# Attention: the values product with the values stationary in four 32-column groups of the array

**Profiler page.** One profiled execution on the slowest core, in us unless ns is written; L12 is line 12 of the kernel. 1 busy time (PEld: TensorE's weight loads), 2 busy tenths in 40 slices (PEclk: granted clock), 3 DMA queues, 4 the chain that ended last, 5 costly groups with the idle time before them and its releaser, 6 DMA issues.

```text
span 87.3 us, 1364 instructions; the slowest of 8 cores (84.9 to 87.3 us)
## 1 busy us (share of the span) xinstructions
PE 73.1 (84%) x395; PEld 57.6 (66%) x397; DVE 57.7 (66%) x148; ACT 46.2 (53%) x106; POOL 56.5 (65%) x47
## 2 busy tenths in 40 slices
PE   4965699999999996999008999999999999999900
PEld 1352536999998553886006778888998988887800
DVE  4346666977954124104999978777789999999440
ACT  2401869999960131404393938899594444343200
POOL 6003898097799019485519299999999999950030
PEclk9999957999998589999975569999999999999996
DMA  1978999989999999999999997797800000000001
GB/s 12 208 210 274 279 285 327 366 240 248 335 297 284 360 353 262 319 369 329 284 294 316 360 343 262 275 155 251 312 8 0 0 0 11 0 0 0 0 0 60
DMA packets 7208, 18.09 MB, mean 207 GB/s; under 512 B 1042, under 2 KB 1954, under 8 KB 7202
## 3 DMA queue, kind: packets, MB, share of 16 engines
q1 hardware_dynamic: 6914, 17.80, 66.1%
q10 hardware_dynamic: 288, 0.22, 1.1%
HBM read 17.88 MB, written 0.13 MB: 206 GB/s over the span
## 4 chain that ended last, share of the span: by engine, by line
PE 45%; DMA 21%; ACT 12%; DVE 8%; issue 6%; POOL 3%; POOLq 1%; SPq 0%; DVEq 0%
PE bank L389 20%; DMA w_up<-in_w_up 15%; PE bank L426 15%; ACT probs L502 8%; DMA w_q<-in_w_q 6%; PE bank L409 5%; ACT up_hi L461 3%; POOL up_lo L802 3%; PE bank L339 1%; PE bank L315 1%; DVE bank L682 1%; DVE neg_max L622 1%; PE bank L449 1%; PE bank L447 1%; ACT parts L475 1%
## 5 line engine op out<-in xcount | busy, mean ns | idle before, releaser
L802 POOL TENSOR_TENSOR up_lo<-w_up,up_hi 128x1024 fp32r<-128x1024 f32 x16 | 38.0, 2378 | 9.5 <-ACT up_hi L461 9.2
L461 ACT ACTIVATE up_hi<-w_up 128x1024 fp32r<-128x1024 f32 x15 | 16.2, 1082 | 8.5 <-DMA w_up<-in_w_up 8.4
L819 POOL TENSOR_TENSOR dn_lo<-w_dn,dn_hi 128x512 fp32r<-128x512 f32 x11 | 14.1, 1289 | 1.8 <-ACT dn_hi L552 1.8
L389 PE MATMUL bank<-up_hi,zT_hi 128*128 128x512 f32 x32 | 11.6, 446 | 0.3 <-ACT zT_hi L516 0.3
L389 PE MATMUL bank<-up_hi,zT_lo 128*128 128x512 f32 x32 | 10.5, 411 | 0.0
L389 PE MATMUL bank<-up_lo,zT_hi 128*128 128x512 f32 x32 | 10.4, 407 | 0.0
L502 ACT ACTIVATE probs<-bank,neg_max 128x128 f32<-128x128 f32 x32 | 9.1, 478 | 0.8 <-DVE neg_max L622 0.8
L552 ACT ACTIVATE dn_hi<-w_dn 128x512 fp32r<-128x512 f32 x11 | 6.9, 624 | 4.5 <-PE bank L426 4.4
L304 PE MATMUL bank<-warm 128*128 128x512 bf16 x23 | 8.1, 484 | 1.2 <-DVE warm L577 1.2
L746 DVE SCALAR_TENSOR_TENSOR hid<-up,scores,bank 128x256 f32<-128x256 f32 x16 | 7.6, 474 | 1.8 <-ACT bank L534 1.8
L282 PEld LDWEIGHTS bank<-v_one,probs_t 128*128 128x128 f32 x64 | 8.2, 192 | 0.3
(11 more groups left out here) (114 smaller groups left out, 126.1 us busy)
## 6 DMA issues: line engine op xcount, KB each, us to landing
w_up<-in_w_up SPq DMA_DIRECT2D x16, 512.0 KB, 9.7
w_dn<-in_w_dn SPq DMA_DIRECT2D x16, 256.0 KB, 10.6
bias<-in_gu_b SPq DMA_DIRECT2D x8, 512.0 KB, 12.4
w_q<-in_w_q SPq DMA_DIRECT2D x1, 256.0 KB, 4.9
w_o<-in_w_o SPq DMA_DIRECT2D x1, 256.0 KB, 9.3
xT<-in_x_t SPq DMA_DIRECT2D x1, 192.0 KB, 3.1
kv_tab<-in_kv_tab ACTq DMA_DIRECT2D x1, 152.5 KB, 3.3
x_own<-in_x_own SPq DMA_DIRECT2D x1, 128.0 KB, 9.5
```

The lines of the kernel that those rows point to most:

```text
L389: m = pe.matmul(b[:, :], zt[:, c, :], w[k][:, c, :], start=i == 0 and c == 0, stop=i == 2 and c == CC - 1)
L461: act.activation(up_hi[e % SPLIT][:, :, :], w_up[e % RAW][:, :, :], ACT.Copy).then_inc(s["up_hi_ready"], 1)
L802: pool.tensor_tensor(up_lo[e % SPLIT][:, :, :], w_up[e % RAW][:, :, :], up_hi[e % SPLIT][:, :, :].bitcast(F32), ALU.subtract).then_inc(s[" ...
L819: pool.tensor_tensor(dn_lo[e % DN_RING][:, :, :], w_dn[e][:, :, :], dn_hi[e % DN_RING][:, :, :].bitcast(F32), ALU.subtract).then_inc(s["dn ...
```

**Timings so far.**

- time, median of 3 runs: 89.58 us (89.26 to 98.6)
- the profiled execution: 89.45 us, span 87.3 us on core 0; the eight cores 84.9 to 87.3 us
- TensorE matmuls busy: 73.1 us, 84% of the span
- VectorE, GpSimd, ScalarE busy: 57.7, 56.5, 46.2 us
- L282 values product: weight loads 8.2 us x64, matmuls 7.6 us x64
- share of the chain that ended last: PE 45%, DMA 21%, ACT 12%, DVE 8%
- granted clock, mean of cores 0 to 7: 0.913, 0.98, 0.925, 0.95, 0.98, 0.94, 0.932, 0.946

**Computes.**

```python
# attention: 32 heads, 8 kv heads, head size 8, window 64; T = 1024, C = 256
q = (x @ wq).reshape(b, t, 32, 8); k, v = (x @ wk), (x @ wv)   # 8 kv heads each
q = q * cos + _rotate_half(q) * sin
k = k * cos + _rotate_half(k) * sin
k = jnp.repeat(k, 4, axis=2); v = jnp.repeat(v, 4, axis=2)
scores = jnp.einsum('bqhd,bkhd->bhqk', q, k) * scale
scores = jnp.where((ki <= qi) & (qi - ki <= 64), scores, -jnp.inf)
attn = jax.nn.softmax(scores, axis=-1)
out = jnp.einsum('bhqk,bkhd->bqhd', attn, v).reshape(b, t, 256)
x = _layernorm(x + out @ wo)
# experts: 16, of which the router picks 4 for each token; H = D = 256
logits = x @ router_weight.T + router_bias
top_val, top_idx = jax.lax.top_k(logits, 4); top_val = softmax(top_val)
gate_up = jnp.einsum('th,ehd->etd', x, gate_up_proj) + gate_up_proj_bias[:, None, :]
glu = gate * jax.nn.sigmoid(gate * 1.702)          # gate and up are clipped at 7
out = jnp.einsum('etd,edh->eth', (up + 1.0) * glu, down_proj) + down_proj_bias[:, None, :]
out = (out * router_scores.T[:, :, None]).sum(axis=0)
return _layernorm(x + out)
```

**Change tried.** The values become the stationary operand and the probabilities stream. For head `g` of a tile the values stand in a slot of 32 columns, of which eight hold the values and the rest are zero, and the product goes to column group `g` of the array and rows `32g` to `32g + 31` of the result. The slots are laid out so that tile `t` of a query block fills rows `8t` to `8t + 7` of each group: the products of the four tiles add up in one region of PSUM, which then holds the transposed result. A second set of four products with ones in place of values gives the sums in the same layout. The rows of `wo` are reordered on the host to match. The result's transpose, its copy and two of the matmuls on dummy data go; the division writes `o_t` directly. ScalarE writes the values to the slots in four copies rather than two, GpSimd clears the slots.

```diff
--- before.py
+++ after.py
@@ -36,8 +36,8 @@
 QK_HEADS = HEADS + 2 * KV
 SCORE_TILES = HALVES * QT * PAIRS
 S_RING, P_RING = 3, 3
-HEAD_COLS = DH + 1
-O_COLS = PAIRS * KV * HEAD_COLS
+TILES = PAIRS * HALVES
+SLOT = GRP * FEAT + DH
 HIGH_AT, HIGH_TAIL = (2, 4, 6), 2
 BIAS_GROUP, BIAS_AFTER = 2, 4
 RAW = 4
@@ -140,12 +140,12 @@
         band = sb("band", [P, P], F32, until_z)
         mask1 = sb("mask1", [P, GRP, P], BF16, until_z)
         k_t = sb("k_t", [P, KV, KEYS], F32R, until_z)
-        v_one = sb("v_one", [P, QT, KV, HEAD_COLS], F32, until_z)
+        v_slots = sb("v_slots", [P, QT, TILES * SLOT], F32, until_z)
+        one_slots = sb("one_slots", [P, TILES * (FEAT + DH)], F32, until_z)
         neg_max = sb("neg_max", [P, SCORE_TILES, GRP], F32, until_z)
         probs = [sb(f"probs{i}", [P, GRP, P], F32, until_z) for i in range(P_RING)]
         probs_t = [sb(f"probs_t{i}", [P, GRP, P], F32, until_z) for i in range(P_RING)]
-        den_inv = sb("den_inv", [P, QT, PAIRS * KV], F32, until_z)
-        o_norm = sb("o_norm", [P, QT, PAIRS * KV, DH], F32, until_z)
+        den_inv = sb("den_inv", [P, QT, P], F32, until_z)
         o_t = sb("o_t", [P, 2, P], F32, until_z)
         until_z.close()
         gate = [sb(f"gate{i}", [P, D]) for i in range(2)]
@@ -170,7 +170,6 @@
         q_rows = b_q[:, 0:C].rearrange("p (w h d) -> p w h d", w=1, d=DH)
         b_pt = bank[6:8]
         b_o = bank[1:3]
-        b_ot = bank[3]
         b_proj, b_z, b_z2, b_logits, b_scores = bank[4], bank[6], bank[7], bank[1], bank[5]
         b_gu = [bank[2], bank[3], bank[6], bank[7]]
         b_ht = bank[0:2]
@@ -182,7 +181,7 @@
             "kv_done", "q_done", "k_terms", "k_scaled", "q_scaled", "k_roped", "q_terms", "q_roped", "q_hi_ready", "k_hi_ready", "k_lo_ready", "q_lo_ready",
             "k_transposed", "q_transposed", "k_t_act", "k_t_dve", "q_t_act", "q_t_dve", "v_ready",
             "s_done", "max_done", "exp_done", "probs_transposed", "p_t_ready", "pv_done",
-            "den_ready", "o_norm_ready", "o_transposed", "o_t_ready", "proj_done",
+            "den_ready", "o_t_ready", "proj_done", "slots_zero", "slots_ready",
             "stats_ready", "mean_var_ready", "var_eps_ready", "rstd_ready", "z_ready", "z_transposed",
             "zT_hi_ready", "zT_lo_ready", "zT_ready", "logits_done", "logits_ready",
             "top_val_ready", "top_idx_ready", "top_idx_f_ready", "top_rel_ready", "top_exp_ready", "top_sum_ready",
@@ -274,21 +273,18 @@
 
             def values(n):
 
-                h, qt, pp = tile_of(n)
+                qt, t = n // TILES, n % TILES
                 pe.wait_ge(s["p_t_ready"], n + 1)
                 for g in range(GRP):
-                    kv = h * GRP + g
-                    at = (pp * KV + kv) * HEAD_COLS
-                    m = pe.matmul(b_o[qt][:, at:at + HEAD_COLS], probs_t[n % P_RING][:, g, :], v_one[:, qt, kv, :], start=True, stop=True)
+                    rows = slice(g * FEAT, (g + 1) * FEAT)
+                    at = t * GRP * FEAT + g * FEAT
+                    pe.matmul(b_o[qt][rows, 0:P], v_slots[:, qt, at:at + FEAT], probs_t[n % P_RING][:, g, :],
+                              start=t == 0, stop=False, tile_position=(0, g * FEAT))
+                for g in range(GRP):
+                    rows = slice(g * FEAT, (g + 1) * FEAT)
+                    m = pe.matmul(b_o[qt][rows, P:2 * P], one_slots[:, t * FEAT:(t + 1) * FEAT], probs_t[n % P_RING][:, g, :],
+                                  start=False, stop=t == TILES - 1, tile_position=(0, g * FEAT))
                 m.then_inc(s["pv_done"], 1)
-
-            def transpose_result(qt):
-
-                pe.wait_ge(s["o_norm_ready"], qt + 1)
-                if qt:
-                    pe.wait_ge(s["o_t_ready"], qt)
-                pe.transpose(b_ot[:, qt * P:(qt + 1) * P], o_norm[:, qt, :, :].rearrange("p h d -> p (h d)"), ident
-                             ).then_inc(s["o_transposed"], 1)
 
             def out_proj():
 
@@ -347,20 +343,17 @@
             keep_warm(WARM_MAX, bank[1])
 
             pe.wait_ge(s["v_ready"], 2)
+            pe.wait_ge(s["slots_ready"], 1)
             for n in range(SCORE_TILES):
                 transpose_probs(n)
                 if n + S_RING < SCORE_TILES:
                     scores_of(n + S_RING)
                 if n >= 1:
                     values(n - 1)
-            transpose_result(0)
-            keep_warm(WARM_LAST, b_pt[0])
             values(SCORE_TILES - 1)
 
             pe.wait_ge(s["x_own_in"], 16)
             pe.matmul(b_proj[:, 0:C], ident, x_own[:, :], start=True, stop=False)
-            keep_warm(1, b_pt[0])
-            transpose_result(1)
             keep_warm(WARM_RESULT, b_pt[0])
             out_proj()
             keep_warm(WARM_NORM, b_pt[0])
@@ -477,8 +470,13 @@
                            ).then_inc(s["q_hi_ready"], 1)
 
             act.wait_ge(s["k_lo_ready"], 1)
+            act.wait_ge(s["slots_zero"], 2)
             for w in range(QT):
-                act.activation(v_one[:, w, :, 0:DH], v_rows[:, 1 - w, :, :], ACT.Copy).then_inc(s["v_ready"], 1)
+                own_slots = v_slots[:, w, :].rearrange("p (r h x) -> p r h x", r=PAIRS, h=HALVES)[:, :, :, 0:GRP * FEAT].rearrange(
+                    "p r h (g c) -> p r h g c", g=GRP)[:, :, :, :, 0:DH]
+                for r in range(PAIRS):
+                    m = act.activation(own_slots[:, r, :, :, :], v_rows[:, 1 - w, :, :].rearrange("p (h g) d -> p h g d", h=HALVES), ACT.Copy)
+                m.then_inc(s["v_ready"], 1)
 
             act.wait_ge(s["k_zero"], 1)
             act.wait_ge(s["k_transposed"], 1)
@@ -631,18 +629,11 @@
 
             def normalise(qt):
 
-                dve.wait_ge(s["pv_done"], SCORE_TILES // QT * (qt + 1))
-                o = b_o[qt][:, 0:O_COLS].rearrange("p (h d) -> p h d", d=HEAD_COLS)
-                dve.reciprocal(den_inv[:, qt, :], o[:, :, DH]).then_inc(s["den_ready"], 1)
+                dve.wait_ge(s["pv_done"], TILES * (qt + 1))
+                dve.reciprocal(den_inv[:, qt, :], b_o[qt][:, P:2 * P]).then_inc(s["den_ready"], 1)
                 dve.wait_ge(s["den_ready"], qt + 1)
-                dve.tensor_tensor(o_norm[:, qt, :, :], o[:, :, 0:DH],
-                                  den_inv[:, qt, :].rearrange("p (h o) -> p h o", o=1).broadcast_to([P, PAIRS * KV, DH]), ALU.mult
-                                  ).then_inc(s["o_norm_ready"], 1)
-
-            def copy_result(qt):
-                dve.wait_ge(s["o_transposed"], qt + 1)
-                dve.tensor_copy(o_t[:, :, qt * Q:(qt + 1) * Q], b_ot[:, qt * P:(qt + 1) * P].rearrange("p (r q) -> p r q", r=2)
-                               ).then_inc(s["o_t_ready"], 1)
+                dve.tensor_tensor(o_t[:, :, qt * Q:(qt + 1) * Q], b_o[qt][:, 0:P].rearrange("p (r q) -> p r q", r=2),
+                                  den_inv[:, qt, :].rearrange("p (r q) -> p r q", r=2), ALU.mult).then_inc(s["o_t_ready"], 1)
 
             for n in range(S_RING):
                 row_max(n)
@@ -652,9 +643,7 @@
                     row_max(n + S_RING)
                 if n == SCORE_TILES // QT:
                     normalise(0)
-            copy_result(0)
             normalise(1)
-            copy_result(1)
 
             def layer_norm(x, st, mv, rs, to, names):
                 stats_ready, mv_ready, rstd_ready, ready = (s[n] for n in names)
@@ -774,9 +763,12 @@
             pool.memset(ident, 0.0).then_inc(s["eye_zero"], 1)
             pool.memset(c_eps, EPS)
             pool.memset(c_minus_half, -0.5)
-            pool.memset(v_one[:, :, :, DH:HEAD_COLS], 1.0)
+            pool.memset(v_slots[:, :, :], 0.0).then_inc(s["slots_zero"], 1)
+            pool.memset(one_slots[:, :], 0.0).then_inc(s["slots_zero"], 1)
             pool.memset(parts[:, :, ROW_PAD:FEAT].bitcast(F32), 0.0).then_inc(s["pool_zero"], 1)
 
+            pool.wait_ge(s["slots_zero"], 2)
+            pool.memset(one_slots[:, :].rearrange("p (t x) -> p t x", t=TILES)[:, :, 0:DH], 1.0).then_inc(s["slots_ready"], 1)
             pool.wait_ge(s["pool_zero"], 1)
             pool.memset(parts[:, 0:HEADS, ROW_PAD:ROW_PAD + 1].bitcast(F32), 1.0).then_inc(s["pool_presets"], 1)
             pool.wait_ge(s["eye_zero"], 1)
@@ -842,7 +834,7 @@
     wq = np.asarray(L0_attn_wq).reshape(C, HALVES, GRP, REP, DH).transpose(0, 1, 3, 2, 4).reshape(C, C)
     wk, wv = np.asarray(L0_attn_wk), np.asarray(L0_attn_wv)
 
-    wo = np.asarray(L0_attn_wo).reshape(HALVES, GRP, PAIRS, 2, DH, C).transpose(3, 2, 0, 1, 4, 5)
+    wo = np.asarray(L0_attn_wo).reshape(HALVES, GRP, PAIRS, 2, DH, C).transpose(3, 1, 2, 0, 4, 5)
     wo = wo.reshape(2, P, C)
     gu = np.asarray(L0_ffn_gate_up_proj).reshape(E, C, D, 2).transpose(0, 1, 3, 2).reshape(E, C, 2 * D)
     gub = np.asarray(L0_ffn_gate_up_proj_bias).reshape(E, D, 2).transpose(0, 2, 1).reshape(1, E, 2 * D)
```

**After the run.** New time over old: 1.0155, so slower.

The changed kernel is slower: 1.0155 times the kernel before, 95% interval 1.0087 to 1.0223, which is about 1.4 us. The profiled execution took 89.77 us, its cores 85.6 to 87.9 us.

A forecast was written before the change was run, and what follows sets the result against it. Bound by attention tiles to about 24 us, expert weights to 39.22 us, TensorE from 46 us. Attention gains or losses were mostly hidden by the weight wait, not summed to the end: 89.4 us, between 88.2 and 91.0.

The forecast's parts named there:

- a little hidden behind a wait: Wait for expert weights landing at 39.22 us: an attention up to 3.7 us later is hidden; little reaches the end.
- the four column groups run side by side, 0.4 to 1.0 us a tile: Attention tiles: if the groups overlap, a tile takes 0.4 to 1.0 us and nothing is lost; serial would be 1.7 us.
- the tail loses 1.1 us: Last product to output projection: transpose (0.42 us), its copy (0.29 us) and hops between go, about 1.1 us.
- an attention earlier by 1 to 3 us meets the same wait on expert weights: Before the scores: ScalarE copies the logits only after the cast of weights landing at 39.22 us, so earlier attention gains little.
- nothing else of the change reaches the end: Whole kernel: little of the change reaches the end; issuing the transfer one to three microseconds later should hardly move its landing.
- products that run one after the other and delay the casts: Strongest way to slower: serial products delay exponentials and the casts freeing the weight ring, transfers run dry; ends near 92 us.
- TensorE sets the end from 46 us on: Last of three stretches: from 46 us to the end the kernel is bound by TensorE.
- something that may give time back: Serial case: about 1 us lost, but TensorE's idle 4.5 us before the scores shrinks, which may return it through the clock.
- the 0.15 us that the prediction gave ScalarE's two more copies: ScalarE copies the values in four pieces rather than two, costing about 0.15 us.

**Why the prediction was wrong.**

The prediction said level, 89.4 us, with a little hidden behind a wait; the measured change was slower by 1.4 us, 1.0155 (1.0087 to 1.0223).

- **That the four column groups run side by side, 0.4 to 1.0 us a tile, was right.** A tile's sixteen passes took 0.64 us, against the 0.97 us that the weight loads took before.
- **That the tail loses 1.1 us was wrong in size.** From the last product to the output projection it went from 1.63 to 1.57 us (core 1). The sum left out that the result now has a divisor in each of 128 columns: the reciprocal took 0.96 us, not 0.26 us, once at the half and once in the tail. The Trainium skill, "VectorE: DVE Perf Modes", section "Walkthrough: the 8-slice pipeline in each mode", says that a reciprocal is an iterative divide repeated eight times, so a cost for each column fits; the two rows give 6.2 ns a column ((0.95 - 0.26) / 112).
- **That an attention earlier by 1 to 3 us meets the same wait on expert weights was right.** It was 0.8 us earlier where the clock was whole, and 1.4 to 2.4 us where the clock of the kernel before had fallen in the attention. Making it another 0.8 us earlier by taking the reciprocal out moved nothing.
- **The step that failed is that nothing else of the change reaches the end.** The prediction saw one way from the products to the transfers, products that run one after the other and delay the casts, and put it at nothing where they run side by side. The main cause that the runs found is the second set of products, that with ones. With dummy matmuls before the scores in both kernels, which take most of the half clock out of the comparison, the changed kernel took 1.0074 of the kernel before; with the four products with ones of each tile left out too it took 0.9932, and with one dummy matmul in their place, which keeps TensorE nearly as busy, 0.9902. The kernel before with the same dummy matmuls took 0.9894 and 0.9897. So in this form the products with ones account for 1.4 to 1.7% of a gap of 1.8%. That they cost as much in the kernels without dummy matmuls, where the 1.0155 was measured, is carried over and not shown.
- **The cost comes, as far as the profiles show, by way of the transfers.** In the three forms with dummy matmuls TensorE's last wait on nearly all cores is for work behind the cast of the thirteenth expert's weights. The latest core got them at 55.29 us with the products with ones and at 54.10 and 54.40 us without them, the mean core at 53.8, 53.3 and 53.4 us, and a core mostly ended 31.6 to 32.1 us after that (two cores, which had half clock after it, 33.1 us). Between 18 and 22 us, inside the attention, the transfers ran at 254 GB/s with these products and at 276 GB/s in both forms without them. It was not the slowest core alone: over the runs behind the ratios the mean core took 85.7 us with them and 85.1 and 85.0 us without, the slowest core 87.0, 86.0 and 85.8 us.
- **A smaller part is the program's last wait**: the transfer queue waits 0.5 us for TensorE's sequencer there, not 0.2 us, in the profiles of the changed kernel and all its variants. That is 0.3 us, about 0.35%.
- **That TensorE sets the end from 46 us on was right for most cores of the kernels as they were, and the prediction's look at the clock stopped short.** From 53 us on TensorE waited on one of eight cores of the changed kernel and on three of the kernel before. On the others what counts is when it starts again after the scores and how long it then runs at half clock. After the earlier attention the idle time ahead of that was longer on average (cores 0 to 3: 4.9 us, where it was 4.3 us), and so was the stretch behind it: these cores spent 6.9, 3.4, 3.4 and 6.8 us at half clock between 40 and 62 us before, and 6.8 to 6.9 us each after. The prediction had the clock only as something that may give time back. Filling this idle time gained 0.8% in the changed kernel and 1.1% in the kernel before, and the gap stayed, so the difference does not need the clock. It does not clear the clock of a share in the 1.0155 either, since with the clock whole the wait on weights took over as the limit.
- **That the change is good by itself and only hidden is not shown.** With a fifth of the transferred bytes left out, and TensorE kept busy before the scores in both kernels, the changed kernel was 3.6% faster than the kernel before in the same form (84.35 against 86.98 us). But most of it is that no core of the changed kernel fell to half clock in the attention, where four of eight fell in the kernel before: on the four others the kernel before took 81.6 us on average, and the changed kernel's cores took 81.7 us. Of the 0.8 us, 0.3 us go in the last wait, and the changed kernel also starts its scores later, 0.2 us on average over all profiles, which is near the 0.15 us that the prediction gave ScalarE's two more copies.

Open is how the products with ones hold up the weights. By 50 us the same bytes had moved within the spread of single profiles (14.62 MB a core on average with them, 14.71 and 14.60 MB without), so the lower rate between 18 and 22 us is made up in part, and no run shows what these products and the transfers share. Not run was the change without the products with ones and without the dummy matmuls, nor the form with fewer bytes without them. Why the last wait is 0.3 us longer is open too.

**What to carry to other kernels.**

Before costing a change in a stage, find every later wait on a transfer, not only the next one, and look at each core: when one of them sets the end, a faster stage is worth nothing and more streaming may cost something. To see whether a change is good by itself, take the masking wait out of both kernels (here by leaving out bias loads) and compare them in that form, and then the cores of equal clock with each other: here the gain of 3.6% was mostly a clock that did not fall. When a layout changes, recount what the small operations work on: a divisor in every column made a 0.26 us reciprocal 0.96 us.

**What the runs showed of the hardware.**

- Matmuls of 32 output columns in four column groups overlap: sixteen f32 passes of 128 columns in 0.64 us, 0.04 us each, against 0.107 us estimated for one alone.
- In the kernel before, whose product streams nine columns behind loads of 128, the granted clock fell to half (1.2 GHz) on four of eight cores in the tail of the attention, although the engine counted as busy (core 2: 2.00 of 2.00 us at 0.50 between 28 and 30 us). In the changed kernel no core fell there; without its products with ones two of eight did, and with a dummy matmul of 512 columns in their place none did.
- Four products of a tile that cost 0.25 us of TensorE, in an attention that was not on the path, cost the kernel 1.4 to 1.7% in the form with dummy matmuls, in which nearly every core waits for weights at 52 to 55 us.
- Between 18 and 22 us, with the DMA engines busy (share 0.95 to 1.01 on average), the mean core's transfers ran at 209 to 258 GB/s in the five profiles with these products and at 270 to 305 GB/s in the six without.
